# A two-layer graph network with mixing and expert layers: the first layer's dense products moved beside the computation of edge slots, and token additions moved to GpSimd in the second output stage

### What is the reference?

```
xn = layernorm(x)
# layer 0, graph part: one of 8 relation products per edge, summed at the edge's target
W = einsum('rb,bio->rio', comp, basis)            # 8 relations from 4 bases
H = einsum('ni,rio->nro', xn, W)
gnn = segment_sum(H[src, etypes], dst) + xn @ loop_weight + bias_param
# layer 0, mixing part: q, k, v from the same xn
qkv = xn @ Wqkv.T + bqkv
...
# layer 1: output of the two parts
gnn = elu(out @ Wo + bo)
mix = attended @ Wproj.T + bproj
x = x + gnn + mix
```

### What does the change do?

The first stage becomes slots_and_dense. Beside the slot computation it loads the tokens in five groups with a semaphore each, measures the layernorm, normalizes on GpSimd, and runs the transposes and the p_lv and p_qk products on TensorE with two PSUM buffers each. ScalarE copies the products out of PSUM, and GpSimd adds the biases and the loop product. The transposed tokens are stored to a new table in HBM (xT_table). VectorE combines the relation weights at the end of its slot chain; the scan over 20 tiles is 20 scans of one tile, each starting at its base, so the mask `keep` and three copies go. GpSimd writes two large constants behind the others. front0 keeps the relation products and the one-hot work, reads the transposed tokens back through four buffers, has four PSUM buffers for p_h, and is written out instead of looping. In out1 the bias b_p, less one, is added to each tile of x by GpSimd, which also adds the graph part; VectorE's addition of the bias to all of x and its last addition per tile go, and the measurement comes one tile later.

```diff
-        keep = sb("keep", [EP, T, EC], F16)
-        col0 = sb("col0", [EP, T])
-        first = sb("first", [EP, T])
+        ones_e = sb("ones_e", [EP, EC], F16)
...
-            sp.dma_start(st.x[:, 0:(T - 1) * D].rearrange("p (t d) -> p t d", d=D),
-                         io["x"][0:(T - 1) * P, :].rearrange("(t p) d -> p t d", p=P)).then_inc(x_in, 16)
+            for g in range(NG - 1):
+                sp.dma_start(st.x[:, g * GT * D:(g + 1) * GT * D].rearrange("p (t d) -> p t d", d=D),
+                             io["x"][g * GT * P:(g + 1) * GT * P, :].rearrange("(t p) d -> p t d", p=P)).then_inc(x_in[g], 16)
+            first = (NG - 1) * GT
+            sp.dma_start(st.x[:, first * D:(T - 1) * D].rearrange("p (t d) -> p t d", d=D),
+                         io["x"][first * P:(T - 1) * P, :].rearrange("(t p) d -> p t d", p=P)).then_inc(x_in[NG - 1], 16)
 
             sp.wait_ge(x_cleared, 1)
-            sp.dma_start(st.x[0:LAST, (T - 1) * D:T * D], io["x"][(T - 1) * P:N, :]).then_inc(x_in, 16)
-            sp.wait_ge(x_in, 32)
+            sp.dma_start(st.x[0:LAST, (T - 1) * D:T * D], io["x"][(T - 1) * P:N, :]).then_inc(x_in[NG - 1], 16)
...
+            for b in range(NB):
...
+            for t in range(T):
+                sp.wait_ge(xT_ready, t + 1)
+                sp.dma_start(st.xT_table[t * P:(t + 1) * P, :], xT[:, t % XR]).then_inc(xT_stored[t % XR], 16)
+            for r in range(XR):
+                sp.wait_ge(xT_stored[r], 16 * (T // XR))
+            sp.wait_ge(basis_in, 16 * (NB + 2))
 
...
+            pool.wait_ge(made, 3)
             pool.affine_select(out=st.ident[:, :], in_=st.ident[:, :], compare_op=ALU.not_equal, fill=1.0,
...
+
+            def norm(t):
+                if t >= 3:
+                    pool.wait_ge(transposed, t - 2)
+                pool.tensor_scalar(xn[:, t % 3], st.x[:, t * D:(t + 1) * D], mean[:, t:t + 1], rstd[:, t:t + 1],
+                                   ALU.subtract, ALU.mult).then_inc(xn_ready, 1)
+
+            def add_lv(t):
+                pool.wait_ge(lv_used, t + 1)
+                pool.wait_ge(xn_ready, t + 1)
+                x = st.x[:, t * D:(t + 1) * D]
+                pool.tensor_tensor(x, x, loop_p[:, t % 2], ALU.add).then_inc(loop_added, 1)
+                v = v1_t[:, :, t * (DH + 1):t * (DH + 1) + DH]
+                pool.tensor_tensor(v, v, b_v[:, :].rearrange("p (h e) -> p h e", h=H), ALU.add).then_inc(v_added, 1)
+
+            def add_qk(t):
+                pool.wait_ge(qk_used, t + 1)
+                part = qk_t[:, :, t * DH:(t + 1) * DH]
+                pool.tensor_tensor(part, part, b_qk[:, :].rearrange("p (g e) -> p g e", g=2 * H), ALU.add).then_inc(v_added, 1)
+
+            pool.wait_ge(rstd_ready, 1)
+            norm(0)
+            norm(1)
+            pool.wait_ge(w_in, 80)
+            for t in range(T):
+                if t + 2 < T:
+                    norm(t + 2)
+                add_lv(t)
+                add_qk(t)
 
         @block.vector
         def _(dve):
             link = Link(dve, dv)
-            dve.wait_ge(consts, NCONST)
-
             dve.wait_ge(edges_in, 48)
             link.inc(dve.tensor_scalar(e_i[:, :], dst_i[:, :], 7, None, ALU.logical_shift_right))
             link(dve.tensor_scalar(dst_i[:, :], dst_i[:, :], P - 1, None, ALU.bitwise_and))
             link.inc(dve.tensor_copy(e_tile[:, :], e_i[:, :]))
             link(dve.tensor_scalar(e_a[:, :], src_i[:, :], float(R * P), 1.0, ALU.mult, ALU.add))
-            link(dve.scalar_tensor_tensor(out=e_b[:, :], in0=et_i[:, :], scalar=float(P), in1=e_a[:, :], op0=ALU.mult, op1=ALU.add))
-            link(dve.tensor_tensor(e_i[:, :], e_b[:, :], dst_i[:, :], ALU.add))
+            link(dve.scalar_tensor_tensor(out=e_a[:, :], in0=et_i[:, :], scalar=float(P), in1=e_a[:, :], op0=ALU.mult, op1=ALU.add))
+            link(dve.tensor_tensor(e_i[:, :], e_a[:, :], dst_i[:, :], ALU.add))
             link.inc(dve.tensor_scalar(src_i[:, :], e_i[:, :], 11, None, ALU.logical_shift_right))
             link(dve.tensor_scalar(et_i[:, :], e_i[:, :], 2047, None, ALU.bitwise_and))
             link.inc(dve.tensor_copy(st.rec_hi[:, :, 0:CB], src_i[:, :].rearrange("p (t c) -> p t c", t=T)))
             link.inc(dve.tensor_copy(st.rec_lo[:, :, 0:CB], et_i[:, :].rearrange("p (t c) -> p t c", t=T)))
+
+            for g in range(NG):
+                dve.wait_ge(x_in[g], 16 if g < NG - 1 else 32)
+                for t in range(g * GT, (g + 1) * GT):
+                    link.inc(dve.bn_stats(stats[:, t * 6:(t + 1) * 6], st.x[:, t * D:(t + 1) * D]))
+            dve.wait_ge(dv, link.base + link.k)
+            layernorm_stats(dve, link, st, stats, mean, sd, taken=True)
+            dve.sem_inc(var_ready, 1)
+            dve.wait_ge(sd_ready, 1)
+            link(dve.reciprocal(rstd[:, :], sd[:, :]))
+            dve.sem_inc(rstd_ready, 1)
+            dve.wait_ge(consts, NCONST)
 
...
@@ -229,18 +320,14 @@
             link(dve.tensor_scalar(base[:, :], cum[:, :], float(SUP * P), -1.0, ALU.mult, ALU.add))
             link(dve.tensor_tensor(base[0:EP, :], base[0:EP, :], p_t[0:EP, 1, 0:T], ALU.add))
 
-            link(dve.tensor_tensor(cmp_s[:, :, :], cum[0:1, :].unsqueeze(1).broadcast_to([1, NSUP, T]),
...
-            link(dve.tensor_copy(scan[:, :, :], hot[:, :, :]))
-            link(dve.tensor_copy(scan[:, :, 0], first[:, :]))
-            flat = "p t c -> p (t c)"
-            link(dve.tensor_tensor_scan(scan[:, :, :].rearrange(flat), keep[:, :, :].rearrange(flat),
-                                        scan[:, :, :].rearrange(flat), 0.0, ALU.mult, ALU.add))
+            for t in range(T):
+                link.inc(dve.tensor_tensor_scan(scan[:, t], ones_e[:, :], hot[:, t], base[0:EP, t:t + 1], ALU.mult, ALU.add))
+            dve.wait_ge(dv, link.base + link.k)
             link(dve.tensor_tensor(scan[:, :, :], scan[:, :, :], hot[:, :, :], ALU.mult))
             link(dve.tensor_reduce(e_a[:, :], scan[:, :, :].rearrange("p t c -> p c t"), AX, ALU.add))
...
+                        link(dve.tensor_scalar(out, basis[:, b], c, None, ALU.mult))
+                    else:
+                        link(dve.scalar_tensor_tensor(out=out, in0=basis[:, b], scalar=c, in1=out, op0=ALU.mult, op1=ALU.add))
+
+        @block.scalar
+        def _(act):
+            act.wait_ge(var_ready, 1)
+            nc.scalar.activation(sd[:, :], sd[:, :], ACT.Sqrt).then_inc(sd_ready, 1)
+
+            def turned(t):
+                act.wait_ge(transposed, t + 1)
+                if t >= XR:
+                    act.wait_ge(lv_ready, t - XR + 1)
+                    act.wait_ge(qk_ready, t - XR + 1)
+                    act.wait_ge(xT_stored[t % XR], 16 * (t // XR))
+                nc.scalar.copy(xT[:, t % XR], p_x[:, t % 2, 0:D]).then_inc(xT_ready, 1)
+
+            turned(0)
+            act.wait_ge(v1_made, 1)
+            for t in range(T):
+                if t + 1 < T:
+                    turned(t + 1)
+                act.wait_ge(lv_ready, t + 1)
+                if t >= 2:
+                    act.wait_ge(loop_added, t - 1)
+                nc.scalar.copy(v1_t[:, :, t * (DH + 1):t * (DH + 1) + DH], p_lv[:, t % 2, D:].rearrange("p (h e) -> p h e", h=H))
+                nc.scalar.copy(loop_p[:, t % 2], p_lv[:, t % 2, 0:D]).then_inc(lv_used, 1)
+                act.wait_ge(qk_ready, t + 1)
+                nc.scalar.copy(qk_t[:, :, t * DH:(t + 1) * DH], p_qk[:, t % 2].rearrange("p (g e) -> p g e", g=2 * H)).then_inc(qk_used, 1)
+
         @block.tensor
         def _(pe):
...
+            def turn(t):
+                pe.wait_ge(xn_ready, t + 1)
+                if t >= 2:
+                    pe.wait_ge(xT_ready, t - 1)
+                for k in range(K):
+                    last = pe.transpose(p_x[:, t % 2, k * P:(k + 1) * P], xn[:, t % 3, k * P:(k + 1) * P], st.ident[:, :])
+                last.then_inc(transposed, 1)
+
+            def prefix():
+                pe.wait_ge(counted, 1)
+                pe.matmul(p_t[:, 0, 0:T], ones[0:EP, :], tcount[:, :], start=True, stop=True)
+                pe.matmul(p_t[0:EP, 1, 0:T], upper[0:EP, 0:EP], tcount[:, :], start=True, stop=True).then_inc(prefixed, 1)
+
+            turn(0)
+            pe.wait_ge(w_in, 80)
+            for t in range(T):
+                if t + 1 < T:
+                    turn(t + 1)
+                if t == PREFIX_AT:
+                    prefix()
+                pe.wait_ge(xT_ready, t + 1)
+                for out, w, used, ready in ((p_lv, w_lv, lv_used, lv_ready), (p_qk, w_qk, qk_used, qk_ready)):
+                    if t >= 2:
+                        pe.wait_ge(used, t - 1)
+                    for k in range(K):
+                        last = pe.matmul(out[:, t % 2], xT[:, t % XR, k * P:(k + 1) * P], w[:, k], start=k == 0, stop=k == K - 1)
+                    last.then_inc(ready, 1)
 
 
...
+            def load(t):
+                if t >= XR:
+                    sp.wait_ge(h_ready, 4 * (t - XR + 1))
```

(199 more changed lines are left out.)

129 lines of the change are left out of this document (38 added, 91 removed).

### Where does the old version spend its time?

The page is one execution under the profiler, slowest core; times in us unless marked ns, Lnnn a source line. Parts: engine busy times, 40 slices in busy tenths (PEclk is TensorE's granted clock), DMA queues, the critical chain, the costliest instruction groups (busy, mean ns, idle before and its releaser), DMA issues. The chain is left out here.

```text
span 2700.5 us, 32757 instructions
## 1 busy us (share of the span) xinstructions
PE 2173.6 (80%) x9692; PEld 1366.3 (51%) x9692; DVE 1507.0 (56%) x3023; ACT 691.6 (26%) x1862; POOL 859.9 (32%) x879
## 2 busy tenths in 40 slices
PE   0199997788878887779968927777777788999999
PEld 0055564334434443656644625555555675566665
DVE  6976666567576665543326537777777774121121
ACT  0011111011111111213322234444444323323222
POOL 2000001656565562025541046666666400000000
PEclk9999998899998999679988959999999988999999
DMA  1111111323232235523332147767676630000000
GB/s 45 37 62 62 66 74 64 89 82 84 80 84 81 80 88 46 196 57 59 55 55 86 46 142 197 203 195 201 198 198 198 131 111 1 8 0 8 8 8 7
DMA packets 112803, 236.12 MB, mean 87 GB/s; under 512 B 22585, under 2 KB 67020, under 8 KB 109961
## 3 DMA queue, kind: packets, MB, share of 16 engines
q0 software_dynamic: 56784, 160.68, 23.4%
q1 hardware_dynamic: 55864, 73.57, 8.2%
HBM read 193.62 MB, written 40.57 MB: 87 GB/s over the span
## 5 line engine op out<-in xcount | busy, mean ns | idle before, releaser
L609 POOL DMA_INDIRECT rows<-h_table,row_rel x372 | 358.2, 963 | 663.8 <-SPq L531 439.0
L1928 POOL DMA_INDIRECT rows_g<-g_table,row_src x372 | 351.7, 946 | 357.4 <-POOLq L95 143.3
L2080 PE MATMUL p_ag<-rows_g,oh_g 128*128 128x260 f32 x1488 | 420.2, 419 | 41.3 <-issue 41.3
L2080 PEld LDWEIGHTS p_ag<-rows_g,oh_g 128*128 128x128 f32 x1488 | 264.3, 197 | 72.4 <-issue 47.1
L864 PE MATMUL p_agg<-rows,oh 128*128 128x256 f32 x744 | 214.4, 426 | 34.8 <-DVE x L660 22.4
L2434 DVE SCALAR_TENSOR_TENSOR x<-p_yf,cw_f,x 128x256 f32<-128x256 f32 (+1 forms) x160 | 66.5, 477 | 278.6 <-PE p_yf L2594 278.6
L1973 DVE TENSOR_TENSOR rows_g<-rows_g,p_e 128x2048 f32<-128x2048 f32 x93 | 212.1, 2280 | 3.1 <-ACT p_e L2030 3.1
L729 DVE TENSOR_TENSOR fT<-a_sb,p_sel 128x512 f32<-128x512 f32 x200 | 129.0, 685 | 122.8 <-PE p_sel L912 83.7
L864 PEld LDWEIGHTS p_agg<-rows,oh 128*128 128x128 f32 x744 | 143.4, 207 | 103.3 <-issue 51.7
L2063 PE MATMUL p_n<-node_g,ohT_g 128*128 128x16 bf16 x1116 | 82.3, 171 | 123.8 <-ACT n_g L2023 91.5
L2063 PEld LDWEIGHTS p_n<-node_g,ohT_g 128*128 128x128 bf16 x1116 | 77.4, 99 | 203.6 <-issue 163.9
(11 more groups left out here) (436 smaller groups left out, 3375.6 us busy)
## 6 DMA issues: line engine op xcount, KB each, us to landing
h_table<-h_out SPq DMA_DIRECT2D x20, 1024.0 KB, 3.8
where_g<-d_table SPq DMA_DIRECT2D x93, 128.0 KB
w<-in_L_ffn_W SPq DMA_DIRECT2D x16, 512.0 KB, 9.1
rows<-h_table,row_rel POOLq DMA_INDIRECT x372
rows_g<-g_table,row_src POOLq DMA_INDIRECT x372
g_table<-row SPq DMA_DIRECT2D x20, 260.0 KB
f<-in_L_ffn_W SPq DMA_DIRECT2D x16, 256.0 KB, 6.4
x_acc<-x SPq DMA_DIRECT2D x1, 2560.0 KB
```

The lines of the kernel that those rows point to most:

```text
L609: pool.indirect_dma_start(rows[:, r, j], None, st.h_rows, bass.IndirectOffsetOnAxis(ap=st.row_rel[:, at:at + 1], axis=0)).then_inc(gathere ...
L1928: pool.indirect_dma_start(rows[:, r, j], None, st.g_table, bass.IndirectOffsetOnAxis(ap=st.row_src[:, at:at + 1], axis=0)).then_inc(gather ...
L2080: last = pe.matmul(p_a[:, k % NS, h, 0:HALF], oh[:, r, j], rows[:, r, j, h * HALF:(h + 1) * HALF], start=j % SUP == 0, stop=j % SUP == SUP ...
```

### What were the times without the change?

| | |
|---|---|
| time, median of 3 runs | 2694.18 us (2691.63 to 2695.94) |
| the profiled execution | 2702.34 us, its span 2700.5 us |
| PE (TensorE matmul) | 2173.6 us busy, 80% |
| DVE (VectorE) | 1507.0 us busy, 56% |
| ACT (ScalarE) | 691.6 us busy, 26% |
| POOL (GpSimd) | 859.9 us busy, 32% |
| mean granted TensorE clock | 0.933 |

### Did it help?

Change in run time: -2.5%.

| | before | after |
|---|---|---|
| time, median | 2692.92 us (2691.63 to 2695.94) | 2625.43 us (2622.63 to 2634.28) |
| ratio, 95% interval | | 0.9753 (0.9728 to 0.9779) |
| span of the profiled execution | 2700.5 us | 2620.9 us |
| start to first gather of the first layer | 459.7 us | 407.1 us |
| from there to the second output stage ("the middle") | 1699.3 us | 1678.2 us |

The kernel is 67.5 us faster. The time lies inside the predicted range of 2585 to 2632 us, 24 us above the 2601 us that was named. The stretches are those of the two profiled executions; the medians are over four executions each, so the two don't add up to the same difference.

A forecast was written before the change was run, and what follows sets the result against it. The prediction took VectorE's chain to bound the first two stages and TensorE the third. From 2694.2 us it subtracted 88 for the front and 5 for the output stage: about 2601 us, range 2585 to 2632.

The forecast's parts named there:

- The shortened loop: Third stage: loses 84 us of TensorE products and input transposes, becomes shorter by that, and begins near 115 us instead of 127.
- start and reload: Around the shortened loop: some 8 us kept back from the front's saving for store, reload and start.
- The output stage: Second output stage: the 5.5 us bias addition leaves the start, where TensorE idles 11.3 us; 5 us taken as gain.
- The first stage: Ahead of the loop: VectorE's chain, both VectorE stages' 100 us less about 4 us for copies, ends near 110 us.
- the front: First stage and shortened loop together: saves 88 us, with some 8 us kept back for store, reload and start.
- GpSimd's pace: First stage: GpSimd must follow, at an estimated 2.4 us a tile, below TensorE's 4.2 us.
- the bad case: First stage: if GpSimd's additions of two operands cost twice the estimate, the stage grows by some 20 us.
- its strongest danger: First stage: GpSimd over 9 us a tile beside VectorE, stage ends near 205 us, time about 2702 us; slower given 0.02.
- the dense part: First stage, TensorE's work beside VectorE's chain: starts near 22 us, ends near 106 us if TensorE sets its pace.

### Why was the prediction right in direction and range, and where it missed?

**The shortened loop: close, by two errors that nearly cancel.** The prediction moved 84 us of TensorE work (the loop/value and query/key products and their transposes) out of a loop that TensorE filled, and kept 8 us back for start and reload, 76 us net. The loop went from 327 us to 253.2 us, 74 us less, with TensorE busy 249.2 us of it. But the work that left was 78 us: a tile took 16.16 us and now takes 12.25, times 20. The 84 us are busy times of groups that overlap at their ends (four products are recorded with 1.88 us together, and the next four begin 1.72 us after the first of them began). And start and reload cost 4.4 us, not 8. Most of these are the first tile's relation products, 10.10 us instead of 7.03, at a granted clock of 0.55 after 11.8 us in which TensorE stood idle.

**The output stage: right.** Forecast 5 us for taking the bias addition from the start of the stage; the stage went from 95.3 to 89.6 us, and this part alone made the kernel 5.5 us faster (ratio 0.9978, 0.9962 to 0.9994). TensorE's wait for the scaled tiles fell from 11.3 to 1.1 us.

**The first stage: this step failed.** The prediction took VectorE's chain there to be the sum of its two parts as they had run alone, 100 us less 4 for copies that go, and let it end near 110 us, so that the loop would begin 12 us earlier. It ended at 149.1 us, and the loop began 22 us later than in the kernel before. That is why the front, from the start to the first gather (the stage that reads the table behind the loop), gave 52.6 us and not 88.

**Main cause.** The kernel got faster because 74 us left a loop that TensorE filled, and by less than forecast because VectorE's chain ahead of that loop is longer by 32 us beside GpSimd's new work on the tokens. With the four GpSimd operations on the tokens left out (TensorE then transposed the tokens as they were), and every other engine's work kept, VectorE ended the stage at 117.2 us instead of 149.1, the first gather came 31.2 us earlier, and the time was 2600.6 us instead of 2625.4. The 31.9 us are made of:

| part of VectorE's chain, us | with GpSimd's work | without | difference |
|---|---|---|---|
| wait for the prefix matmuls | 12.0 | 3.6 | 8.4 |
| 20 scans | 24.2 | 16.5 | 7.7 |
| relation weights | 33.2 | 23.1 | 10.1 |
| the small operations between | | | 5.7 |

The first row is an effect at second hand. GpSimd's first normalizations were held back behind VectorE's 7.24 us comparison (three of them took 10.74 us together, where one takes 1.22 us later), so TensorE's first transpose came at 35.4 us instead of 26.9, and the prefix matmuls (two small ones that add up VectorE's counts, and that VectorE's chain waits for), queued behind four tiles, at 52.8 us instead of 44.5. About 1.2 us of this is the first normalization itself, which the kernel without GpSimd's work doesn't wait for. The other rows are direct: the relation weights took up to 1.38 + 3.82 us a relation while GpSimd worked and 0.49 + 2.33 us once it had ended.

The trace shows whose turn it is: an instruction that runs into a long one of the other engine ends just behind it. A GpSimd addition of 0.73 us took 7.03 us behind a VectorE multiplication of 7.42 us, and a VectorE bit operation of 0.33 us took 4.38 us behind a GpSimd iota of 4.34 us. VectorE's 13.79 us reduction held nothing up. The Trainium skill, page "SBUF — State Buffer", section "Who interferes with whom", describes a port pair that the two engines share as an exclusive lock, taken by VectorE instructions with two SBUF inputs against GpSimd's reads and by 2-port modes against any GpSimd work, and never by a reduction. By that rule the addition and the reduction come out as they did, and the scans, which read two SBUF tensors and grew from 16.5 to 24.2 us, agree as well. The bit operation agrees if it ran in a 2-port mode, which no run here shows by itself.

**The rest of that step.** Without GpSimd's token work the chain still ended 7 us behind the forecast 110 us. Against the kernel before, the first two bit operations took 4.9 us more beside GpSimd's last two writes of constants (4.1 us of it the one beside the iota), and the scan cut in twenty 2.2 us more (16.5 instead of 14.3 us). The forecast also added busy times, which leave out 3.6 us of small gaps between the instructions, and the statistics of the layernorm took 3.2 us less than before (6.6 instead of 9.8 us).

**GpSimd's pace.** The estimate was 2.4 us a tile, with twice that as the bad case. Undisturbed, a round of its four operations took 3.7 us (99.28 to 103.00 us in the trace). That is level with TensorE's undisturbed 3.66 us a tile (forecast: 4.2), and 20 such rounds from 26.9 us on would end near 101 us, an estimate, ahead of VectorE; in the whole stage GpSimd took 111.2 us for 20 tiles, 5.6 us each. The prediction named GpSimd slow beside VectorE as its strongest danger. It is both engines that lost time, and VectorE, on the path, is the one that counted. Two sums of the prediction are off here: even at 4.8 us a tile the dense part would end near 118 us, so the stage would grow by 8 us and not 20, and a first stage that ends near 205 us gives 2696 us and not 2702.

**The range was met by luck.** The two changed stretches account for 58.3 us (52.6 in the front, 5.7 in the output stage). From 2692.9 us that would be 2634.6 us, just outside the range of 2585 to 2632. The medians differ by 67.5 us in one comparison and 64.6 us in the other, and the 6 to 9 us more come from the part of the kernel between the two stretches, which the forecast puts at nothing and of which no run shows that the change shortens it.

**What stays open.** That part, same code in every variant, took from 1678 to 1699 us in eight traces, so 6 to 9 us more or less is within its scatter. The scatter goes with TensorE's clock (busy 1332.5 us at 0.90 in the longest, 1314.0 us at 0.92 in the shortest); what sets that clock was not found. Both traces of the whole change have about 1678 us there, which could also be a small effect of the change; a kernel with the old front had 1683.6 us, and one with the new front 1694.5, so no run shows it to be one. Which of GpSimd's four operations costs VectorE most was not tried either.

### What carries over to other kernels?

When work moves to GpSimd beside a VectorE chain, don't add up lengths measured alone. List VectorE's instructions that read two tensors from SBUF, and its copies and operations with a scalar (one of these took 1.38 us instead of 0.49), and expect both engines to stretch where these meet GpSimd's work: here the scans grew from 16.5 to 24.2 us and the relation weights from 23.1 to 33.2 us. VectorE's reductions stood beside it at their full speed (13.79 us with and without GpSimd's work). The move took 78 us of TensorE work out of the loop, and 32 us were given back because VectorE and the engine that was to help held each other up. A wait that is taken out of such a chain gives back little (with the prefix matmuls put behind the first tile instead of the fourth the wait shrank by 10 us, and the first gather came 4 us earlier), as long as the same amount of contested work remains.

### What did the runs show of the hardware?

- GpSimd's normalization of 128 x 256 elements with two scalars per partition took 1.21 us at least, its additions of two tensors of the same size 0.72 us (`x` and the loop product) and 0.63 us (`v` and its bias) at least: the form with one tensor input was the slower one.
- The 20 scans of 340 columns took 0.90 us each alone, up to 1.87 us beside GpSimd. Behind a single large instruction the other engine stood still (7.03 us for a 0.73 us addition); where both engines ran many short ones, both went on with a loss (scans 1.28 us on average instead of 0.90, relation products 1.04 us instead of 0.75, GpSimd's round of four operations up to 6.1 us instead of 3.7).
